# A mixture-of-experts kernel whose tile and expert numbers are read into registers without run-time comparison and assertion

### What does this kernel compute?

```python
def _L0_ffn_ref(hidden_states, Wr, br, W1, b1, W2, b2, ln_w, ln_b):
    E, TOP_K, H, F = 8, 2, 128, 512
    x = hidden_states.reshape(-1, h)
    logits = x @ Wr.T + br
    topk_vals, topk_idx = jax.lax.top_k(logits, TOP_K)
    topk_w = jax.nn.softmax(topk_vals, axis=-1)
    out = jnp.zeros_like(x)
    for e in range(E):
        cw = jnp.sum(topk_w * (topk_idx == e), axis=-1)
        y = jax.nn.gelu(x @ W1[e].T + b1[e], approximate=False) @ W2[e].T + b2[e]
        out = out + cw[:, None] * y
    z = out + x
    ...                      # layer norm over the features
    return z.reshape(bsz, seqlen, h)
x = x + _L0_ffn_ref(_L0_cond_ref(x, cond_512, ...), ...)
```

### What does the change do?

SyncE's two reads of a slot no longer name a range for the value, so nothing is compared and asserted at run time, and the value carries no known range into the address. TensorE's read goes through another call, which keeps the known range for the compiler and leaves out the check at run time.

```diff
-                    tile = sp.value_load(slot_tab[p:p + 1, r, 1:2], min_val=0, max_val=TILES - 1)
+                    tile = sp.value_load(slot_tab[p:p + 1, r, 1:2])
                     load(xg[:, n % NX], xs[bass.ds(tile * 128, 128), :], xg_in[n % NX])
-                    expert = sp.value_load(slot_tab[p:p + 1, r, 0:1], min_val=0, max_val=E - 1)
+                    expert = sp.value_load(slot_tab[p:p + 1, r, 0:1])
...
                     transpose(pxg, xg[:, n % NX, 0:F]).then_inc(s["xg_ps"], 1)
-                    expert_of[n] = pe.value_load(slot_tab[p:p + 1, c, 0:1], min_val=0, max_val=E - 1)
+                    expert_of[n] = nc.values_load(slot_tab[p:p + 1, c, 0:1], (mybir.EngineType.PE,), min_val=0, max_val=E - 1,
+                                              skip_runtime_bounds_check_because="worked out from counts")
```

### What did one profiled run look like?

How to read it: one execution, slowest core, us unless ns; L and a number is a source line. 1 busy time by engine, 2 the same in 40 slices (tenths; PEclk the granted TensorE clock), 3 DMA queues, 4 the chain that set the end, 5 groups by cost and what they waited for, 6 DMA issues and landing times.

```text
span 380.0 us, 7562 instructions
## 1 busy us (share of the span) xinstructions
PE 263.6 (69%) x2022; PEld 235.0 (62%) x2022; DVE 272.3 (72%) x499; ACT 221.4 (58%) x649; POOL 171.3 (45%) x168
## 2 busy tenths in 40 slices
PE   4125724755759988988997997799787999891000
PEld 2005604645648986976995997698677888791000
DVE  3679999999999989988998995942900000019996
ACT  3342351454468599588689756748563676670632
POOL 6000008308408736855874872786773444443000
PEclk9999955866958999999999998999998999996555
DMA  6999994101156176136527515623755666686016
GB/s 239 405 420 415 412 423 191 43 35 37 54 149 170 44 181 167 48 88 165 128 64 169 155 50 121 170 74 93 186 147 141 172 167 167 158 265 257 31 34 187
DMA packets 35219, 62.90 MB, mean 166 GB/s; under 512 B 5389, under 2 KB 18911, under 8 KB 34923
## 3 DMA queue, kind: packets, MB, share of 16 engines
q1 hardware_dynamic: 29851, 52.11, 45.4%
q0 software_dynamic: 4320, 8.47, 6.3%
q10 hardware_dynamic: 1008, 1.84, 1.4%
HBM read 34.33 MB, written 28.52 MB: 165 GB/s over the span
## 4 chain that ended last, share of the span: by engine, by line
DVE 34%; PE 24%; issue 12%; SPq 10%; ACT 10%; DMA 5%; POOL 3%; ACTq 0%; POOLq 0%
DVE av L574 8%; PE pH L825 6%; DVE prod L538 5%; PE pY L839 5%; SPq L209 5%; DVE SF L540 4%; PE pO L771 4%; PE pZ L771 4%; SPq L237 3%; SPq L239 3%; DMA xg<-xs 2%; ACT h L423 2%; DVE kT L676 2%; POOL xs L317 2%; DVE av L673 1%
## 5 line engine op out<-in xcount | busy, mean ns | idle before, releaser
L317 POOL DMA_INDIRECT xs<-zrow,row_x x64 | 78.9, 1233 | 96.6 <-DVE zrow L605 78.0
L323 POOL DMA_INDIRECT yd<-yb,xg x71 | 86.6, 1220 | 77.1 <-ACT yb L431 53.8
L839 PE MATMUL pY<-w2T,h 128*128 x568 | 76.9, 279 | 6.6 <-ACT yb L431 4.4
L423 ACT ACTIVATE h<-pH,w1b 128x128 f32<-128x128 f32 x224 | 64.6, 380 | 23.6 <-PE pH L825 23.6
L839 PEld LDWEIGHTS pY<-w2T,h 128*128 128x128 f32 x568 | 70.6, 195 | 9.1 <-issue 9.1
L574 DVE TENSOR_TENSOR av<-pair 128x2048 f32<-128x2048 f32 x32 | 71.2, 2287 | 0.3
L825 PE MATMUL pH<-xgT,w1b 128*128 128x128 f32 x448 | 65.7, 293 | 7.2 <-issue 3.7
L825 PEld LDWEIGHTS pH<-xgT,w1b 128*128 128x128 f32 x448 | 58.5, 204 | 13.5 <-issue 10.9
L672 DVE TENSOR_TENSOR av<-av 128x512 f32<-128x512 f32 x8 | 5.3, 668 | 64.8 <-DMA av<-yd 64.6
L771 PE MATMUL pO<-ident,av 128*128 128x128 f32 x256 | 35.8, 301 | 8.5 <-DVE av L574 8.5
L538 DVE TENSOR_TENSOR prod<-pX,pair 128x4608 f32<-128x4608 f32 x8 | 39.6, 4952 | 2.8 <-ACT pair L376 2.8
(11 more groups left out here) (135 smaller groups left out, 364.9 us busy)
## 6 DMA issues: line engine op xcount, KB each, us to landing
xs<-fill SPq DMA_DIRECT2D x21, 780.0 KB, 13.2
w1b<-in_w1s_dram SPq DMA_DIRECT2D x56, 258.0 KB, 2.9
xg<-xs SPq DMA_DIRECT2D x71, 65.0 KB, 2.4
av<-yd SPq DMA_DIRECT2D x8, 512.0 KB, 6.9
prod<-in_w1s_dram SPq DMA_DIRECT2D x8, 258.0 KB, 2.8
w2T<-in_w2t_dram SPq DMA_DIRECT2D x1, 2048.0 KB, 24.9
xall<-in_x_dram SPq DMA_DIRECT2D x1, 2048.0 KB, 28.9
out_dram<-av SPq DMA_DIRECT2D x8, 256.0 KB, 2.2
```

Source lines behind the costliest of these rows:

```text
L317: GP.indirect_dma_start(xs, index, zrow[:, c * J + j, t, :], None).then_inc(scattered[c], 16)
L323: GP.indirect_dma_start(yd, index, yb[:, n % NY, :], None, bounds_check=C * 128 * J * TOP - 1, oob_is_err=False).then_inc(y_out[n % NY], 16)
L423: last = A.activation(h[:, n % 2, q], pH[n % 2][:, 128 * q:128 * q + 128], ACT.Gelu, bias=weights[:, FF + q:FF + q + 1])
L839: PE.matmul(py, h[:, u, q], w[:, bass.ds(expert * (Q * F) + q * F, F)], start=q == 0, stop=False)
```

### What were the times without the change?

| | before |
|---|---|
| median of 3 runs | 382.18 us |
| the profiled execution | 381.71 us, span 380.0 us |
| TensorE matmul busy | 263.6 us (69%) |
| VectorE busy | 272.3 us (72%) |
| ScalarE busy | 221.4 us (58%) |
| GpSimd busy | 171.3 us (45%) |
| mean granted TensorE clock | 0.887 |
| token loads `xg<-xs` | 71, 2.4 us from issue to landing |
| weight loads `w1b`, `prod`, `pair` `<-in_w1s_dram` | 2.8 to 2.9 us from issue to landing |

### What was expected?

SyncE's issue of slots was taken to pace the kernel: 8.8 us in the tail, 1.6 us before the last scatter and 0.6 us for TensorE's reads, about 11 us off 382.2, gave 371 us, 8 times in 10 between 364 and 378.

### Did it help?

Faster: a run takes 3.3% less time than it did.

The changed kernel takes 368.26 us (median of 4 runs, 366.56 to 369.2) against 381.53 us; the ratio is 0.9672, with a 95% interval of 0.96 to 0.9744; ratios leave out slow runs, such as the 431.68 us of the kernel before. The profiled execution has a span of 366.7 us, 13.3 us less than before.

The account below looks back on a forecast made before the run.

Parts of the forecast that it names:

- The pace of SyncE: Behind the last scatter, SyncE issues 22 slots one after another at 2.34 us each and TensorE follows.
- The size of one read: Comparison and assertion take 0.26 us with gaps in a SyncE read; 0.4 us a slot was reckoned, 8.8 us for 22.
- the 0.15 us piece: Behind SyncE's read, possibly largely a wait for the value; then only about 0.11 us a read goes, time about 376 us.
- The floor of TensorE: Behind the last scatter, TensorE's 1.95 us between two token transposes would hold a SyncE slot shortened to 1.82 us.
- The 369 us that the prediction gives for TensorE at its floor: Whole kernel's time, about 369 us, if TensorE is at its floor; lower if its reads cost more than counted.
- TensorE's own read: TensorE's 71 reads lose their comparison, counted at 0.6 us because VectorE sets the pace over long stretches before 240 us.
- The part ahead of the last scatter: Before the last scatter, SyncE's pace over some four slots gives 1.6 us; TensorE's reads were counted at 0.6 us.
- The way to a slower time: SyncE's addresses need wider arithmetic, a slot gains 0.3 us, about 390 us; slower by over 2% had chance 0.05.

### Why was the prediction right?

The kernel was forecast at 371 us (364 to 378) and took 368.26 us.

**The main cause.** Behind the last scatter SyncE issues 22 slots in a row, and the combination of the results can't start before its queue is through. A read of a tile or expert number with a checked range took SyncE 0.26 us more than one without. A slot with two reads fell from 2.31 to 1.80 us where nothing disturbed it and from 2.34 to 1.87 us on average, and the stretch from the landing of the last scatter to the results' load from 51.9 to 41.5 us. With the change made for these 22 slots alone the kernel took 373.06 us against 382.32 us before, and with SyncE's reads changed alone 372.41 us against 382.49 us: 9 to 10 of the 13 us.

**The pace of SyncE was read rightly.** The prediction took the equal steps of SyncE's queue in the chain of waits, ending in the results' load, as the pace of the whole stretch. TensorE's read changed alone left the stretch at 52.2 us, so TensorE was indeed following. The Trainium skill (DMA: Bandwidth & Descriptors, "Issuing engines are not separate DMA queues") says that the time a sequencer takes to initiate a DMA is usually small relative to the DMA itself. Here a load took SyncE 2.34 / 2 = 1.17 us to prepare and issue and landed 2.4 to 2.9 us after its issue, so it is smaller in this trace too; but the landings overlap and the issues do not, and so the smaller time set the pace.

**The size of one read was set too low.** The prediction feared that the 0.15 us piece behind the read was largely a wait for the value, which the address arithmetic would take over, and reckoned with 0.2 us a read. The trace shows no such wait: without the check the arithmetic starts 0.04 us behind the read. All of the 0.26 us went. For the 22 slots the prediction had 22 x 0.4 = 8.8 us; the average slot lost 0.47 us, 22 x 0.47 = 10.3 us, and the stretch 10.4 us. The undisturbed slot lost 0.51 us; the difference went into loads that SyncE took longer to issue.

**The floor of TensorE was nearly the right size, but it acted otherwise.** The prediction said that a slot could not fall below TensorE's 1.95 us, taken from two neighbouring token transposes. TensorE's slots then ran at 2.01 us, with TensorE busy for 28.00 of 28 us. SyncE's slots ran below that, at 1.87 us: its token buffers let it go ahead of TensorE, and the first results' load waits for the results of only 14 of the 22 slots. SyncE was through at 322.70 us and the last of these results was stored at 322.93 us, so the floor held the load back by about 0.2 us. That the two ends met was luck: the prediction had not worked it out. With eight weight loads moved ahead of the last scatter SyncE was through 8.1 us earlier, and the results' load came only 1.9 us earlier: there the floor does set the end. The 369 us that the prediction gives for TensorE at its floor does not follow from its own terms: 22 x 0.39 + 4 x 0.39 + 0.6 = 10.7 us would make it 371.5 us.

**TensorE's own read was mis-sized.** The prediction counted 0.6 us for TensorE's 71 reads, because VectorE sets the pace over long stretches before 240 us; changed alone they gave 2.4 us (380.08 against 382.49 us; by the interval of the ratio 1.3 to 3.8 us). The reason holds only until 120 us: from 121 to 240 us the chain of waits of the kernel before has pieces of TensorE and ScalarE and none of VectorE. There each chunk's token transpose is followed openly by the read, 0.50 us before and 0.19 us after. The chunk between 175 and 206 us took 30.73 us from scatter to scatter before and 30.16 us with TensorE's read changed, whatever SyncE's reads were, and such leads add up: where the clock stayed at 1.00 from 120 us up to there, the first scatter of the last chunk but one was issued at 234.5 us with this read unchecked (three profiles) and at 236.5 to 236.7 us with it checked (two profiles).

A second cost shows only once SyncE is faster: with SyncE's reads alone changed TensorE's slot behind the last scatter was 2.13 us, with all three 2.01 us, about 1.7 us over the 14 slots. The times are too coarse to confirm it: the ratios of the two part changes multiply to 0.9734 x 0.9933 = 0.9669, and the whole change has 0.9672.

**The part ahead of the last scatter was set too low, mainly by that read.** The prediction had 2.2 us for it: 1.6 us for SyncE's slots before the last scatter and those 0.6 us. With slots 0 to 48 changed alone the kernel gained 4.5 us (interval of the ratio 0.9865 to 0.9932, so 2.6 to 5.2 us). Taking off the 2.4 us of TensorE's read leaves about 2 us for SyncE's, near the 1.6 us counted. Single profiles are a poor guide to this part, since the granted clock fell to 0.50 for about 3.4 us in some of them: in the kernel before at 232 to 236 us, in the changed kernel at 148 to 151 us and again at 240 to 243 us. The first of these cost the kernel before about 2 us. In the changed kernel the chunk with 148 to 151 us took 31.83 us from scatter to scatter (143.86 to 175.69 us), against 30.30 us with TensorE's read alone changed and a clock of 1.00 (143.88 to 174.18 us).

**The way to a slower time did not come.** Without a known range the address might have needed wider arithmetic. The trace shows the same two pieces, 0.05 and 0.03 us, ahead of each load.

### What carries over to other kernels?

When an engine's queue issues many small loads with addresses read at run time, look at the pieces of one issue in the chain of waits, not only at the transfer: here 0.51 of 2.31 us a slot were two range checks, and they set the pace of 22 slots in a row. Ask then what is next, and count how many slots it has to wait for: here the results of 14 slots at TensorE's 2.01 us were ready 0.2 us behind SyncE's 22 slots at 1.87 us, so taking 7 us more off SyncE's queue gave only a further 1.3 us by the medians (366.93 against 368.26 us), within the noise of the two ratios. A cost that is hidden behind one queue, like TensorE's check, comes to light when that queue gets faster, so try both ends. And before two single profiles are compared, look at the granted clock of the stretch in both: here a few microseconds at 0.50 moved a scatter by 1.5 to 2 us, nearly as much as TensorE's read gave in all.

### What did the runs show of the hardware?

A checked read is dear on SyncE beside the read itself: 0.26 us of check, with its gaps, for 0.27 us of read, while a piece of address arithmetic takes 0.03 to 0.05 us. On TensorE the same check costs 0.31 us (0.50 against 0.19 us) where the engine has run dry, but 0.12 us a slot (2.13 against 2.01 us at a granted clock of 1.00) where matmuls are in hand. The Trainium skill (Advanced Engine Details and Errata, "Sequencer Loop") says that engine instructions can be read and queued while a control instruction runs; a cost that is partly hidden under matmuls agrees with that.

The landing of a scatter behind the same issue varied from 2.26 to 4.32 us between the profiles, and SyncE's issue of a slot's load, 0.33 us as a rule, took 0.6 to 1.5 us now and then.

Around the last scatter TensorE was idle for 3.4 us or more (3.4 us in the kernel before, 6.3 us in the changed one), and in every profile its granted clock was 0.50 (1.2 GHz) when it took up work again or some 0.1 us later. It rose to 1.00 (2.4 GHz) after 3.4 to 3.7 us of work in three profiles and after 6.0 to 6.5 us in the other four. In the profile with the last 22 slots changed, whose reads there are those of the changed kernel, the rise came late, the first two steps between token transposes took 7.03 us against 5.85 us, and the stretch was 42.6 us against 41.5 us.
